# Adapter: token maxima and token scores in the shared banks, four units a batch each

## What was changed

The tokens' maxima and scores leave the maximum and score banks and become ordinary units of the shared banks. Each is halved: `top` is now four units of two heads (one bank, 512 columns), and `qs` four units of 128 rows and four heads (384 columns). They are spread over more steps. The pairs' maxima and scores no longer wait for token units, and the semaphores for that go. ScalarE reads the `qs` units, so they are released through `turned`. GpSimd's split of the tokens' probabilities goes into its two steps, by unit, where before it followed both pair splits. The waits on `q_scored` in `mask_tokens` and in the `rows` copy become waits for the unit `("qs", b - 2, 1, 1)`.

```diff
         add(0, "ot", 9)
+        add(0, "top", 1, 0)
+        add(0, "top", 3, 3)
         if (b := batch(g, -2)):
             out.append((0, ("x", b)))
+        add(0, "qs", 5, 0, 1)
+        add(0, "qs", 6, 1, 1)
...
         add(1, "xv", 4)
-        add(1, "qs", 4, 0)
-        add(1, "qs", 5, 1)
+        add(1, "qs", 4, 0, 0)
+        add(1, "qs", 5, 1, 0)
         if (p := pair(g, WEIGH)) is not None:
             out += [(1, ("weigh", p, group)) for group in (2, 3)]
-        add(1, "top", 1, 0)
-        add(1, "top", 2, 1)
+        add(1, "top", 1, 1)
+        add(1, "top", 2, 2)
         add(1, "rows", 0)
...
-    ELSEWHERE = ("weigh", "top", "qs", "s2", "p2", "xv")
+    ELSEWHERE = ("weigh", "s2", "p2", "xv")
     pre = [("ctx", 0), ("x", 0), ("wt",)]
-    order = Order(pre + [key for g in range(SLOTS) for _, key in items(g) if key[0] not in ELSEWHERE], ("mt", "d1", "e1"))
+    order = Order(pre + [key for g in range(SLOTS) for _, key in items(g) if key[0] not in ELSEWHERE], ("mt", "d1", "e1", "qs"))
...
-                for t in range(QT):
-                    if (b := batch(g, 4 + t)) is not None:
-                        pool.wait_ge(q_exped, b * QT + t + 1)
-                        whole = probs_q[:, t, 0:AH * CDIM]
-                        nc.gpsimd.tensor_tensor(probs_ql[:, t, 0:AH * CDIM], whole, whole.bitcast(BF16)[:, 1::2],
-                                                ALU.subtract).then_inc(q_split, 1)
...
+                        elif at == step and key[0] == "qs":
+                            pool.wait_ge(turned, order.turned(key))
+                            cols = slice(key[3] * 4 * CDIM, (key[3] + 1) * 4 * CDIM)
+                            whole = probs_q[:, key[2], cols]
+                            nc.gpsimd.tensor_tensor(probs_ql[:, key[2], cols], whole, whole.bitcast(BF16)[:, 1::2],
+                                                    ALU.subtract).then_inc(q_split, 1)
...
-                            _, b, t = key
-                            act.wait_ge(q_scored, b * QT + t + 1)
+                            _, b, t, n = key
+                            act.wait_ge(filled, order.filled(key))
                             if b > 0:
                                 act.wait_ge(filled, order.filled(("qw", b - 1)))
-                            nc.scalar.activation(probs_q[:, t, 0:AH * CDIM].rearrange("p (j k) -> p j k", j=2),
-                                                 score_bank[:, :].rearrange("p (j k) -> p j k", j=2)[:, :, 0:APAIRS * CDIM],
-                                                 ACT.Exp, scale=SCALE).then_inc(q_exped, 1)
+                            nc.scalar.activation(probs_q[:, t, n * 4 * CDIM:(n + 1) * 4 * CDIM], shared[order.bank(key)][:, 0:4 * CDIM],
+                                                 ACT.Exp, scale=SCALE).then_inc(turned, 1)
...
-                            dve.wait_ge(top_filled, b * 2 + n + 1)
-                            nc.vector.reduce_max(top_q[:, CDIM + 4 * n:CDIM + 4 * n + 4],
-                                                 max_bank[0:CDIM, :].rearrange("p (h k) -> p h k", h=4), AX.X).then_inc(top_read, 1)
+                            dve.wait_ge(filled, order.filled(key))
+                            nc.vector.reduce_max(top_q[:, CDIM + 2 * n:CDIM + 2 * n + 2],
+                                                 shared[order.bank(key)][0:CDIM, :].rearrange("p (h k) -> p h k", h=2), AX.X).then_inc(emptied, 1)
...
-                    after(pe, top_read, extra_fills(g, 1))
...
-                    after(pe, q_exped, extra_fills(g, 4))
...
-            def top(g, b, n):
+            def top(b, n):
 
                 j = b % 2
                 if n == 0:
                     pe.wait_ge(emptied, order.read(("rows", b)))
                     pe.wait_ge(cm_ready, b + 1)
-                after(pe, top_read, b * 2 + n)
-                after(pe, max_read, issued(g, MAX))
-                for h in range(4):
-                    mm = nc.tensor.matmul(max_bank[0:CDIM, h * SEQ:(h + 1) * SEQ], c_m[j][0:3 * HT, 4 * n + h, :],
+                bank_ = claim(("top", b, n))
+                for h in two:
+                    mm = nc.tensor.matmul(bank_[0:CDIM, h * SEQ:(h + 1) * SEQ], c_m[j][0:3 * HT, 2 * n + h, :],
                                           r_s[j][0:3 * HT, :], start=True, stop=True)
-                mm.then_inc(top_filled, 1)
-
-            def token_scores(g, b, t):
-
-                j = b % 2
-                if t == 0:
+                mm.then_inc(filled, 1)
+
+            def token_scores(key):
+
+                _, b, t, n = key
+                if (t, n) == (0, 0):
                     pe.wait_ge(emptied, order.read(("mq", b)))
-                after(pe, q_exped, b * QT + t)
-                after(pe, exped, issued(g, SCORE))
-                for n in two:
-                    mm = nc.tensor.matmul(score_bank[:, n * 512:n * 512 + 4 * CDIM], r_s[j][:, t * P:(t + 1) * P],
-                                          c_m[j][:, 4 * n:4 * n + 4, :], start=True, stop=True)
-                mm.then_inc(q_scored, 1)
+                bank_ = claim(key)
+                nc.tensor.matmul(bank_[:, 0:4 * CDIM], r_s[b % 2][:, t * P:(t + 1) * P], c_m[b % 2][:, 4 * n:4 * n + 4, :],
+                                 start=True, stop=True).then_inc(filled, 1)
 
             def weigh_tokens(b):
-                pe.wait_ge(q_split, (b + 1) * QT)
+                pe.wait_ge(q_split, (b + 1) * 2 * QT)
```

More of the change, by code:

```diff
@@ L1366, in items @@
         return out
-    ELSEWHERE = ("weigh", "top", "qs", "s2", "p2", "xv")
+    ELSEWHERE = ("weigh", "s2", "p2", "xv")
     pre = [("ctx", 0), ("x", 0), ("wt",)]
-    order = Order(pre + [key for g in range(SLOTS) for _, key in items(g) if key[0] not in ELSEWHERE], ("mt", "d1", "e1"))
+    order = Order(pre + [key for g in range(SLOTS) for _, key in items(g) if key[0] not in ELSEWHERE], ("mt", "d1", "e1", "qs"))
     def issued(g, lag):
         return ROUNDS * max(0, min(UNITS, g - lag + 1))
-    def extra_fills(g, first):
-        return sum(4 * b + first + n < g for b in range(NB) for n in range(2))
     stack = ExitStack()
@@ L1511, in adapter @@
         cm_ready = sem("cm_ready")
[L1512 to L1515, removed]
         q_split = sem("q_split")
@@ L1597, in mask_tokens @@
             def mask_tokens(b):
-                after(pool, q_scored, (b - 1) * 2)
+                if b >= 2:
+                    pool.wait_ge(filled, order.filled(("qs", b - 2, 1, 1)))
                 nc.gpsimd.tensor_tensor(c_m[b % 2][0:3 * HT, :, :], c_s[:, b, None, :].to_broadcast([3 * HT, AH, CDIM]),
@@ L1613, in slot @@
                     nc.gpsimd.tensor_tensor(rows, rows, bo_row[:, None, :].to_broadcast([P, QT, HID]), ALU.add).then_inc(x_bo_ready, 1)
-                if (p := pair(g, SCORE)) is not None:
-                    for n in range(p * ROUNDS, (p + 1) * ROUNDS):
+                for step in range(ROUNDS):
+                    if (p := pair(g, SCORE)) is not None:
+                        n = p * ROUNDS + step
                         pool.wait_ge(exped, n + 1)
@@ L1619, in slot @@
                                                 whole.bitcast(BF16)[:, 1::2], ALU.subtract).then_inc(probs_split, 1)
-                if (b := batch(g, 4)) is not None:
-                    pool.wait_ge(xv_hi, b + 1)
-                    nc.gpsimd.tensor_tensor(xv_l[:, :, :, 0:AD], tokens(b), xv_h[:, :, :, 0:AD], ALU.subtract).then_inc(xv_ready, 1)
-                for t in range(QT):
-                    if (b := batch(g, 4 + t)) is not None:
-                        pool.wait_ge(q_exped, b * QT + t + 1)
-                        whole = probs_q[:, t, 0:AH * CDIM]
-                        nc.gpsimd.tensor_tensor(probs_ql[:, t, 0:AH * CDIM], whole, whole.bitcast(BF16)[:, 1::2],
-                                                ALU.subtract).then_inc(q_split, 1)
+                    for at, key in items(g):
+                        if at == step and key[0] == "xv":
+                            pool.wait_ge(xv_hi, key[1] + 1)
+                            nc.gpsimd.tensor_tensor(xv_l[:, :, :, 0:AD], tokens(key[1]), xv_h[:, :, :, 0:AD], ALU.subtract).then_inc(xv_ready, 1)
+                        elif at == step and key[0] == "qs":
[4 more added lines that the diff above has]
+                                                    ALU.subtract).then_inc(q_split, 1)
                 if g in PIECE:
                     pool.wait_ge(probs_split, issued(g, SCORE))
-                    pool.wait_ge(q_split, extra_fills(g + 1, 4))
+                    after(pool, q_split, sum(key[0] == "qs" for s in range(g + 1) for _, key in items(s)))
                     self_weights.low(pool, PIECE[g])
@@ L1674, in extra @@
                 elif what == "rows":
-                    after(act, q_scored, (b - 1) * 2)
+                    if b >= 2:
+                        act.wait_ge(filled, order.filled(("qs", b - 2, 1, 1)))
```

(6 more changed lines are left out.)

## The computation

```python
def _mha(q, k, v, heads=8):
    ...
    scores = jnp.einsum('bhqd,bhkd->bhqk', qh, kh) * d ** (-0.5)
    probs = jax.nn.softmax(scores, axis=-1)
    out = jnp.einsum('bhqk,bhkd->bhqd', probs, vh)
...
hs = _mha(hidden_states @ Wq, enc @ Wk, enc @ Wv)
ca_q1 = jnp.einsum('btc,th->bch', ca, Wq_ca)
ca_q1 = ca_q1[:, indices, :]
ca_hs1 = _mha(ca_q1, residual, residual)       # maxima and scores of the tokens
ca_hs2 = _mha(ca_hs1 @ Wq, ca @ Wk_ca, ca @ Wv_ca)
out = (hs + ca_hs2) @ Wout + b_out + residual
```

## Baseline

| | before |
|---|---|
| median of three runs | 1379.3 us |
| profiled execution | 1376.87 us |
| its span in the trace | 1375.0 us |
| PE busy | 1272.2 us (93%) |
| DVE busy | 963.3 us (70%) |
| ACT busy | 779.5 us (57%) |
| POOL busy | 810.6 us (59%) |

### Profiler output for the unedited kernel

One profiled execution on the slowest core, in us unless ns is written; L12 is line 12 of the kernel. 1 busy time (PEld: TensorE's weight loads), 2 busy tenths in 40 slices (PEclk: granted clock), 3 DMA queues, 4 the chain that ended last, 5 costly groups with the idle time before them and its releaser, 6 DMA issues. The chain is left out here.

```text
span 1375.0 us, 39629 instructions
## 1 busy us (share of the span) xinstructions
PE 1272.2 (93%) x16812; PEld 1084.5 (79%) x16812; DVE 963.3 (70%) x1758; ACT 779.5 (57%) x1420; POOL 810.6 (59%) x866
## 2 busy tenths in 40 slices
PE   4889999976999999999889999999999999999597
PEld 3677777755989989899757888888888888887597
DVE  4677887734777777777457767686867676765584
ACT  2366666644656665665346656565656665655364
POOL 2278887657645655555426656566656565667364
PEclk9999999957999999999969999999999999999798
DMA  6001110002000000000010000000010000000000
GB/s 133 21 11 50 50 35 2 2 7 65 2 2 2 2 3 2 2 2 2 1 42 8 2 8 2 8 2 8 1 49 2 2 2 2 2 2 2 13 15 25
DMA packets 31992, 20.40 MB, mean 15 GB/s; under 512 B 21415, under 2 KB 30347, under 8 KB 31819
## 3 DMA queue, kind: packets, MB, share of 16 engines
q1 hardware_dynamic: 31819, 17.88, 5.2%
HBM read 16.56 MB, written 1.31 MB: 13 GB/s over the span
## 5 line engine op out<-in xcount | busy, mean ns | idle before, releaser
L530 POOL TENSOR_TENSOR cross_probs_l<-cross_probs 128x1024 f16<-128x1024 f32 x160 | 302.6, 1893 | 54.6 <-ACT cross_probs L614 54.6
L614 ACT ACTIVATE cross_probs<-cross_score 128x1024 f32<-128x1024 f32 x160 | 163.9, 1024 | 189.4 <-PE cross_score L844 189.4
L698 DVE TENSOR_REDUCE cross_top<-cross_max 128x2 f32<-128x1024 f32 x160 | 195.7, 1223 | 63.6 <-PE cross_max L818 63.6
L1618 POOL TENSOR_TENSOR ad_probs_l<-ad_probs 128x1024 f16<-128x1024 f32 x64 | 120.8, 1893 | 91.2 <-ACT ad_probs L1692 90.8
L530 POOL TENSOR_TENSOR self_probs_l<-self_probs 128x1024 f16<-128x1024 f32 x80 | 151.4, 1892 | 1.2 <-ACT self_probs L614 1.2
L864 PEld LDWEIGHTS cross_pv<-cross_v_h,cross_probs 128*128 128x128 bf16 x1280 | 117.1, 98 | 38.0 <-issue 26.8
L614 ACT ACTIVATE self_probs<-self_score 128x1024 f32<-128x1024 f32 x80 | 81.9, 1024 | 110.9 <-PE self_score L844 110.8
L864 PE MATMUL cross_pv<-cross_v_h,cross_probs 128*128 128x65 bf16 x1280 | 135.7, 196 | 6.1 <-POOL cross_probs_l L530 5.3
L865 PE MATMUL cross_pv<-cross_v_l,cross_probs 128*128 128x64 f16 x1280 | 134.4, 194 | 0.0
L866 PE MATMUL cross_pv<-cross_v_h,cross_probs_l 128*128 128x65 bf16 x1280 | 134.0, 194 | 0.0
L844 PE MATMUL cross_score<-cross_qk_h 64*128 64x256 f32 x640 | 120.5, 373 | 0.0
(11 more groups left out here) (438 smaller groups left out, 4792.4 us busy)
## 6 DMA issues: line engine op xcount, KB each, us to landing
ad_ctx_rows<-in_ctx SPq DMA_DIRECT2D x8, 192.0 KB, 2.8
cross_ctx_rows<-in_ctx SPq DMA_DIRECT2D x8, 192.0 KB, 2.6
sw_raw<-in_L_xattn_wq SPq DMA_DIRECT2D x2, 640.0 KB, 6.1
sw_raw<-in_L_xattn_wk SPq DMA_DIRECT2D x2, 640.0 KB, 4.8
sw_raw<-in_L_xattn_wv SPq DMA_DIRECT2D x2, 640.0 KB, 5.2
cw_raw<-in_L_xattn_wq SPq DMA_DIRECT2D x2, 640.0 KB, 4.2
lr_raw<-in_L_xattn_w_ff SPq DMA_DIRECT2D x2, 640.0 KB
out<-x_rows SPq DMA_DIRECT2D x8, 160.0 KB, 1.9
```

Source lines behind the costliest of these rows:

```text
L530: nc.gpsimd.tensor_tensor(probs_l[:, n % PR, :, :].rearrange("p j k -> p (j k)"), whole, whole.bitcast(BF16)[:, 1::2], ALU.subtract).then_ ...
L614: nc.scalar.activation(probs[:, n % PR, :, :].rearrange("p j k -> p (j k)"), score_bank[:, :], ACT.Exp, scale=SCALE).then_inc(exped, 1)
L698: nc.vector.reduce_max(out, scores, AX.X).then_inc(max_read, 1)
L1618: nc.gpsimd.tensor_tensor(probs_l[:, n % PR, :, :].rearrange("p j k -> p (j k)"), whole, whole.bitcast(BF16)[:, 1::2], ALU.subtract).then_ ...
```

## Expected

The prediction took TensorE to bound the adapter, busy 234.08 of 257 us, with at most 23 us of idle time to win. From 1379.3 us it took 16 us of waits and added 6 us: about 1369 us, range 1358 to 1382.

## Timing with the edit

Slower: a run takes 1.4% more time than it did.

The kernel after the change takes 1396.74 us (median of 4 runs, 1390.34 to 1402.05), the one before 1378.92 us (4 runs). The ratio is 1.0137, with a 95% interval of 1.0106 to 1.0169: slower by 18 us, beyond the top of the predicted range.

What follows compares the result with a forecast made beforehand.

Steps and rivals of the forecast that it cites:

- What the change removes: Adapter: TensorE's waits at the pair maxima and token scores, at most 18 us, of which about 16 us count as removable.
- The little added work: Adapter, ScalarE: four 384-column exps (about 0.5 us each) for two of 768 add some 0.4 us a batch, off the path.
- The price of the shared banks: Adapter, slot with ot: maxima and q projection wait for busy banks, 0.7 us a batch, near 6 us over eight.
- My theory that the clock falls because TensorE idles at these very waits: Adapter, forecast for extra matmuls ahead of the waits: half clock follows idle stretches, a good half of the loss; about 1386 us.
- The strongest way to the other side: Adapter: the shared ring becomes the limit; 24 waits of about 0.7 us cost 17 to 20 us, giving about 1382 us.

Runs made afterwards that it cites:

- e3: Not a follow-up run: the unit of the token branch's output in the shared banks, whose bank a token maxima unit takes after the change; the maxima waited 5.9 us there.

## Afterwards

### Why the prediction was wrong

**What the change removes: right.** It was forecast that some 16 us of waits would go: the pair maxima waiting for token reduces, and the token scores waiting for the pairs' exp. The trace had 18.2 us of them before and 1.3 us after. For most of the wait at the pair maxima (11.5 us) the trace named no releaser; that it was this one is borne out, as 10.0 us of it came back with the maxima put back. The little added work was right too: an exp of 384 columns took 494 ns, forecast at about 0.5 us.

**The price of the shared banks: the term that was too small.** It was forecast at 0.7 us a batch, 6 us in all, in the one slot of a batch that holds the transposed attention output (`ot`), at the maxima and at the q projection. There the maxima did wait, 5.9 us for the bank of e3 (the token branch's output); the q projection did not. Three more waits were left out: 6.7 us where a maxima unit takes the bank of the context unit, 5.4 for GpSimd's split of the token scores, and 3.3 at the x transpose. Together that is 21.3 us. The x transpose follows the same unit in its bank as before the change, so its wait is not due to a new unit; with the maxima put back it was 0.2 us. The prediction counted fills over a batch. What decides is what lies between a unit and the third one after it. In one slot of the trace after, TensorE filled the context unit and two more within a microsecond (from 223.24 us) and then claimed the first bank again. ScalarE had to end an exp before its cast of that unit (0.57 us), and VectorE's subtraction (0.69 us) came behind that; TensorE waited 1.35 us. The removed waits (18.2 - 1.3 = 16.9 us) and the added ones (21.3 us) nearly cancel.

**The clock: the step that was missing.** The sum took every matmul as before. But over seven batches, which lasted 18.0 us longer, the same matmuls kept TensorE busy 12.7 us longer; the other 5.3 us are idle. Time at half clock (1.2 GHz) rose from about 34 to 61 us in those batches. One batch at full clock throughout (2.4 GHz) took 32.1 us, another, at a mean of 0.73, 38.0 us, with TensorE busy 6.7 us more for 20.5 us at half clock. At that rate the clock explains some 9 of the 12.7 us, an estimate; what makes up the rest is open.

**The main cause.** The change put new waits in the place of those it removed, and TensorE spent 27 us more at half clock; by the estimate of 9 us against 5.3 us of idle time, that second part is the larger. The tokens' maxima in the shared banks, where they stand, bring it about. With the maxima alone back in their old banks the kernel took 1379.05 us; with the scores alone put back, 1394.57 us, nearly the 1396.74 us of the whole change. With the units kept in the ring and moved within their slots, it took 1379.35 us. Neither repair shortened the waits by much: over the seven batches TensorE was idle 23.7 and 22.3 us, for 24.4 us after the change, but at half clock only 10 and 31 us, for 61. With 22 unused matmuls a batch ahead of the waits the changed kernel took 1380.26 us, with 8 us at half clock. So some 16 us come back though TensorE has more to do. Not all of the time at half clock is the change's doing, since the kernel before also had 34 us of it. Each of these traces is one execution, and the clock differs between executions of one kernel.

**The idle gap alone is not the switch.** My theory that the clock falls because TensorE idles at these very waits did not hold. With the same matmuls behind the waits, the waits stayed at 7.4 and 5.7 us, and the idle time in the seven batches at 27.7 us, but only 7 us were at half clock. That execution took 1396.54 us and the median was 1402.51 us, as nothing hid the extra work. The Trainium skill, in "TensorE: Matmul & The Clock Gate", section "A second HAM failure mode: psum-queue depth-cycling", tells of a kernel that goes back and forth between the two clocks because of small idle times between groups of matmuls while it cycles through PSUM banks. The trace after agrees so far: none of TensorE's waits from 60 to 310 us is longer than 1.5 us, and the clock went up and down all the same. The runs with more or with as many idle times, 27.7 and 23.7 us with 7 and 10 us at half clock, show that such idle times do not suffice here. What remains open is when exactly the clock falls, and why the maxima in the ring make it fall for longer.

**The strongest way to the other side** was named as ring waits eating up the gain, 24 waits of 0.7 us, at about 1382 us. The traced waits were 22, of 21.3 us, which is close to that; the clock, which the prediction had not priced, added the rest.

### What to carry to other kernels

In a ring of banks, price a new unit not by the number of fills but by the unit that stands as many places ahead as there are banks: how long its readers take from its fill, and how much matmul work lies between the two. Look at the granted clock batch by batch, before and after; where TensorE is near its limit, a change that only moves its waits can cost more by the clock than by the waits. Compare the same batches of each kernel and not the same stretch of time. Extra matmuls ahead of a wait are a cheap test: if the kernel gets faster with more work, and its granted clock rises, it was losing clock.

### What the runs showed of the hardware

- Waits of at most 1.5 us, three to four a batch, went with stretches at half clock of up to 20 us: the batch from 130.4 to 168.4 us, at a mean of 0.73, had 20.5 us at half clock. Read in steps of 4 us, the changed kernel was below full clock for three to six steps in a row, four times in the seven batches; the kernel before for two in a row, seven times up to 276 us.
- 160 extra matmuls of 256 columns took the changed kernel from 1396.74 to 1380.26 us when they stood ahead of the waits, and to 1402.51 us behind them; time at half clock in seven batches fell from 61 to 8 and 7 us.
- Nearly the same idle time of TensorE went with very different clocks: 24.4 us idle with 61 us at half clock after the change, 23.7 us with 10 us when the maxima were put back.
- The Trainium skill, "TensorE: Matmul & The Clock Gate", section "HAM oscillation — how this bites in real kernels", counts the extra time of throttled work as one half of the throttled time. Here it was less: 20.5 us at half clock in one batch went with 6.7 us more of busy time and 5.9 us more of batch than another at full clock (38.0 against 32.1 us), about a third. Between the kernel after and the one with the maxima put back it was 51 us more at half clock for 19.3 us more of busy time.
